# Maxima cut on GpSimd, fewer and longer blocks of weighings, and an earlier third factor in a one-core macaron block

### What is the reference?

```python
def ffn(x):                         # R = 16, hidden 1376
    gate = x @ gate_w.T + (x @ gate_a.T) @ gate_b.T
    up   = x @ up_w.T   + (x @ up_a.T)   @ up_b.T
    h = silu(gate) * up
    return h @ down_w.T + (h @ down_a.T) @ down_b.T

x = x + 0.5 * ffn(layernorm(x))
x = x + attn(layernorm(x))          # q, k with RoPE; softmax(q k^T / 4, causal) v; then Wo
x = x + 0.5 * ffn(layernorm(x))
```

### Which lines change?

There are three parts. GpSimd and no longer VectorE makes the two bf16 parts of the maxima; the join of the two halves stays on VectorE, and the row maxima have two buffers. The list of blocks goes from eight a group to six: units 4 and 5, and units 6 and 7, are now weighed together. To hold the exponentials, the units of at most 256 columns get tiles of their own, so that the ring of four serves the wide ones alone, and the waits of ScalarE go by the last use of each tile; room for this comes from the ring of pieces in the `Wo` stage, which goes from 8 to 7. And in the opening both parts of the third low-rank factor are made sooner, on ScalarE before the first products of the layer and on VectorE half a step earlier.

```diff
     def blocks(self, g):
-        return [[0], [1, 2, 3], [4], [5], [6], [7], [8], [9, 10, 11]]
+        return [[0], [1, 2, 3], [4, 5], [6, 7], [8], [9, 10, 11]]
...
-                at = sum(exps[:self.filled[last] + 1]) / sum(exps) + block_lag
+                at = sum(exps[:self.filled[last] + 1]) / sum(exps)
+                at += block_lag if self.units[last][1] == P * self.units[last][0] else plain_lag
...
+    def place_probs(self):
+        self.tile, self.weighed, last = {}, {}, {}
+        for g in range(NKV):
+            full = 0
+            for u, (_, _, w) in enumerate(self.units):
+                if w > 2 * P:
+                    tile = full % self.PROBS + (self.PROBS if g >= self.LATE else 0)
+                    full += 1
+                else:
+                    tile = 2 * self.PROBS + (w == P)
+                self.tile[g, u], self.weighed[g, u] = tile, last.get(tile, 0)
+                last[tile] = len(self.units) * g + u + 1
...
-                        if hh == 0:
-                            act.wait_ge(probs_free, NU * g + u + 1)
+                        if hh == 0 and plan.weighed[g, u]:
+                            act.wait_ge(probs_free, PROBS + plan.weighed[g, u])
...
-    def cut(self, dve, g, released):
...
+    def join(self, dve, g, released):
+        plan, rowmax = self.plan, self.rowmax[g % 2]
+        last = rowmax[:, 0:plan.RMAX].rearrange("p (h t) -> p h t", h=HPG)[:, :, QT // 2:QT]
+        dve.wait_ge(self.sm_free, released)
+        self.nc.vector.tensor_tensor(last, last, rowmax[:, plan.RMAX:plan.NS].rearrange("p (h t) -> p h t", h=HPG),
+                                     ALU.max).then_inc(self.m_step, 1)
+
+    def cut(self, pool, g):
+        nc, rowmax = self.nc, self.rowmax[g % 2]
+        pool.wait_ge(self.mT_ps, g)
+        pool.wait_ge(self.m_step, 2 * g + 1)
+        nc.gpsimd.tensor_copy(self.mparts[:, 0, :], rowmax[:, 0:self.plan.RMAX]).then_inc(self.m_step, 1)
+        pool.wait_ge(self.m_step, 2 * g + 2)
+        nc.gpsimd.tensor_tensor(self.mparts[:, 1, :], rowmax[:, 0:self.plan.RMAX], self.mparts[:, 0, :],
                                 ALU.subtract).then_inc(self.m_parts, 1)
...
+                if u == BANK // P and g + 1 < NKV:
+                    maxima.cut(pool, g + 1)
...
         merge.stack_a_high(act, 1)
+        merge.stack_a_high(act, 2)
...
-            if (t, at) == (0, 1):
-                merge.stack_a_high(act, 2)
...
+            if (t, at) == (0, 0.5):
+                merge.stack_a_low(dve, 2)
...
-            if (t, at) == (0, 1):
-                merge.stack_a_low(dve, 2)
...
-    RING = 8
+    RING = 7
...
-            for n in range(4, RING):
+            for n in range(4, RING + 1):
                 load_piece(n)
...
-            for n in range(9, 14):
+            for n in range(9, 13):
                 load_piece(n)
             store_last()
             store_recip(NKV - 1)
+            load_piece(13)
```

More of the change, by code:

```diff
@@ L584 @@
     WO_AT = 10
+    LATE = NKV // 2
     CC = E // P
@@ L616, in __init__ @@
         self.place_maxima()
+        self.place_probs()
         self.place_scores()
@@ L759, in __init__ @@
         self.ident = place_small("ident_bf", [P, P], BF16)
-        self.rowmax = place_small("rowmax", [P, plan.NS])
+        self.rowmax = [place_small(f"rowmax{n}", [P, plan.NS]) for n in range(2)]
         self.mparts = place_small("rowmax_parts", [P, MPART, plan.RMAX], BF16)
-        self.mT = place_small("rowmax_T", [MPART * plan.RMAX, P], BF16)
+        self.mT = [place(f"rowmax_T{n}", [MPART * plan.RMAX, P], BF16, at) for n, at in enumerate((38 * KB, 67 * KB + 256))]
         self.head_in = [sem(f"qk_in_head{hh}") for hh in range(HPG)]
@@ L798, in load_rows @@
         sp.dma_start(self.q[g % SLOTS][SROWS:MROWS, :, :].rearrange("p h t -> p (h t)"),
-                     self.mT[:]).then_inc(self.m_rows, 16)
+                     self.mT[g > 0][:]).then_inc(self.m_rows, 16)
     def constants(self, pool):
@@ L832, in reduce @@
         column, _, _, k0, keys = plan.spans[n]
-        scores, to = self.psum[:, bank, self.columns(n)], self.rowmax[:, column:column + 1]
-        if n == 0 and g:
-            dve.wait_ge(self.m_parts, g)
+        scores, to = self.psum[:, bank, self.columns(n)], self.rowmax[g % 2][:, column:column + 1]
+        if n == 0 and g > 1:
+            dve.wait_ge(self.m_parts, g - 1)
         if (g, n) == (0, 0):
@@ L849, in reduce @@
                                                 op0=ALU.add, op1=ALU.max, accum_out=to).then_inc(self.sm_free, 1)
-    def cut(self, dve, g, released):
-        nc, plan = self.nc, self.plan
-        last = self.rowmax[:, 0:plan.RMAX].rearrange("p (h t) -> p h t", h=HPG)[:, :, QT // 2:QT]
+    def join(self, dve, g, released):
+        plan, rowmax = self.plan, self.rowmax[g % 2]
+        last = rowmax[:, 0:plan.RMAX].rearrange("p (h t) -> p h t", h=HPG)[:, :, QT // 2:QT]
         dve.wait_ge(self.sm_free, released)
[L856 to L861, removed]
+        self.nc.vector.tensor_tensor(last, last, rowmax[:, plan.RMAX:plan.NS].rearrange("p (h t) -> p h t", h=HPG),
[7 more added lines that the diff above has]
+        nc.gpsimd.tensor_tensor(self.mparts[:, 1, :], rowmax[:, 0:self.plan.RMAX], self.mparts[:, 0, :],
                                 ALU.subtract).then_inc(self.m_parts, 1)
@@ L875, in copy @@
         act.wait_ge(self.m_rows, 16 * g)
-        self.nc.scalar.copy(self.mT[:], self.turned(bank)).then_inc(self.st_free, 1)
+        self.nc.scalar.copy(self.mT[g > 0][:], self.turned(bank)).then_inc(self.st_free, 1)
 class FirstLayer:
@@ L1122, in turn @@
                     heads.add_sine(pool, t - 1, c)
+            if (t, at) == (NGROUP - 1, MAXIMA_T_AT - 1):
+                maxima.cut(pool, 0)
             if (t, at) == (NGROUP - 1, 9):
@@ L1308, in turn @@
                     if (g, last) == (0, plan.NS - 1):
-                        maxima.cut(dve, 0, plan.NS)
+                        maxima.join(dve, 0, plan.NS)
             if t and at in (15.5, 16.5):
@@ L1422, in attention_to_end @@
         probs += [place(f"probs{PROBS + n}", [P, HPG, BANK], F32, late_probs + 8 * KB * n) for n in range(PROBS)]
+        probs += [place(f"short_probs{n}", [P, HPG, w], F32, at) for n, (w, at) in enumerate(((2 * P, 68 * KB),
+                                                                                                (P, 20 * KB)))]
         out = [place(f"ctx_out{n}", [P, T], F32, at * KB) for n, at in enumerate((38, 60))]
@@ L1439, in attention_to_end @@
         o_res = [place("o_res0", [P, TILES, E], F32, 120 * KB), place("o_res1", [P, TILES, E], F32, 52 * KB)]
[L1440 to L1443, removed]
+        r_ring = ring("recip_sb", F32, (30, 32, 34, 36, 26, 28, 24))
+        c_ring = ring("ctx_sb", F32, (128, 130, 132, 134, 44, 46, 42))
+        c_cut = ring("ctxT_low", F32R, (128, 130, 132, 134, 44, 46, 42))
+        c_top = ring("ctxT_high", F32R, (12, 14, 16, 18, 48, 50, 8))
         down_w = [place("ffn2_down" + part, [P, FC, E], F32R, at) for part, at in (("H", 0), ("L", DOWN))]
@@ L1456, in probs_tile @@
         def probs_tile(g, u):
-            return probs[u % PROBS + (PROBS if g >= LATE else 0)]
+            return probs[plan.tile[g, u]]
         def o_bank(t, j):
@@ L1993, in _ @@
                         if b == NS - 1:
-                            maxima.cut(dve, g + a, plan.after["span", g + a, b])
+                            maxima.join(dve, g + a, plan.after["span", g + a, b])
                     elif what == "stats":
```

### What did one profiled run look like?

How to read it: one execution, slowest core, us unless ns; L and a number is a source line. 1 busy time by engine, 2 the same in 40 slices (tenths; PEclk the granted TensorE clock), 3 DMA queues, 4 the chain that set the end, 5 groups by cost and what they waited for, 6 DMA issues and landing times.

```text
span 1353.3 us, 19574 instructions
## 1 busy us (share of the span) xinstructions
PE 1324.0 (98%) x7017; PEld 876.9 (65%) x7017; DVE 747.2 (55%) x1954; ACT 518.7 (38%) x992; POOL 287.0 (21%) x315
## 2 busy tenths in 40 slices
PE   5999999999999999999999999999999999999999
PEld 4788888888887653333333333334778888788886
DVE  6442634434356778888899999984622322322212
ACT  4322222212212135777777777776211211112111
POOL 1111142133124111333322122112011111111111
PEclk9899999999999999999999999999999999999999
DMA  6120113244013411432335344346660010200100
GB/s 213 63 76 36 62 30 115 93 190 144 1 49 83 101 39 27 72 56 53 56 58 74 73 126 67 56 117 209 210 220 0 35 60 0 93 1 0 62 1 31
DMA packets 95648, 103.28 MB, mean 76 GB/s; under 512 B 50640, under 2 KB 58832, under 8 KB 94784
## 3 DMA queue, kind: packets, MB, share of 16 engines
q1 hardware_dynamic: 92112, 101.68, 27.8%
q10 hardware_dynamic: 3440, 0.36, 0.2%
HBM read 67.08 MB, written 34.41 MB: 75 GB/s over the span
## 4 chain that ended last, share of the span: by engine, by line
PE 90%; DVE 6%; issue 3%; ACT 0%; DMA 0%; POOL 0%; POOLq 0%; DVEq 0%; ACTq 0%
PE psum L1869 18%; PE psum L1209 18%; PE psum L1185 9%; PE psum L1843 9%; PE psum L1753 9%; PE psum L1732 8%; PE psum L826 8%; PE psum L463 4%; PE psum L1467 3%; DVE masked_scores L847 2%; PE psum L340 1%; DVE rowmax L841 1%; PE psum L475 1%; PE psum L254 1%; PE psum L244 1%
## 5 line engine op out<-in xcount | busy, mean ns | idle before, releaser
L1902 ACT ACTIVATE probs<-psum 128x512 f32<-128x512 f32 (+1 forms) x608 | 304.6, 585 | 84.6 <-PE psum L1732 81.5
L847 DVE CUSTOM_DVE_ANT_0 masked_scores<-psum,mask 128x128 bf16<-128x128 f32 (+3 forms) x512 | 231.7, 483 | 37.8 <-PE psum L826 34.4
L826 PE MATMUL psum<-k_stack,q_stack 96*128 96x512 bf16 (+3 forms) x768 | 227.7, 328 | 4.9 <-DVE rowmax L847 2.2
L1732 PE MATMUL psum<-q_stack,k_stack 98*128 98x512 bf16 (+1 forms) x608 | 219.5, 371 | 0.3 <-ACT probs L1902 0.3
L841 DVE TENSOR_REDUCE rowmax<-psum 128x1 f32<-128x512 f32 x256 | 175.5, 686 | 5.7 <-PE psum L826 4.9
L1753 PE MATMUL psum<-probs,v_ones 128*32 128x512 f32 (+3 forms) x1536 | 150.6, 494 | 0.9 <-DMA v_ones<-values 0.5
L1686 POOL TENSOR_SCALAR_AFFINE_SELECT probs<-probs 128x512 f32<-128x512 f32 x128 | 82.0, 641 | 312.0 <-ACT probs L1902 312.0
L2075 DVE SCALAR_TENSOR_TENSOR ffn_hid<-ffn_hid,psum 128x512 f32<-128x512 f32 (+1 forms) x44 | 30.2, 686 | 188.0 <-ACT ffn_hid L1936 188.0
L1732 PEld LDWEIGHTS psum<-q_stack,k_stack 98*128 98x128 bf16 x608 | 56.9, 97 | 114.9 <-ACT probs L1902 81.6
L826 PEld LDWEIGHTS psum<-k_stack,q_stack 96*128 96x128 bf16 x768 | 72.2, 98 | 89.6 <-issue 18.6
L1692 POOL TENSOR_TENSOR ffn_hidL<-ffn_hid,ffn_hidH 128x512 fp32r<-128x512 f32 (+1 forms) x44 | 56.8, 1292 | 336.6 <-ACT ffn_hidH L1942 336.6
(11 more groups left out here) (157 smaller groups left out, 2570.5 us busy)
## 6 DMA issues: line engine op xcount, KB each, us to landing
q_stack<-q_parts SPq DMA_DIRECT2D x90, 128.0 KB, 4.5
q_parts<-parts SPq DMA_DIRECT2D x48, 128.0 KB, 1.8
ffn_x<-L_attn_x SPq DMA_DIRECT2D x4, 1024.0 KB, 6.1
ffn_res<-L_attn_x SPq DMA_DIRECT2D x4, 1024.0 KB, 8.4
x<-ffn_res SPq DMA_DIRECT2D x16, 256.0 KB, 2.1
context<-ctx_out SPq DMA_DIRECT2D x64, 64.0 KB, 2.6
o_res<-x SPq DMA_DIRECT2D x4, 1024.0 KB, 6.5
ctx_sb<-context SPq DMA_DIRECT2D x16, 256.0 KB, 6.6
```

Of the source, the lines that this page charges most:

```text
L826: self.nc.tensor.matmul(self.psum[:, bank, self.columns(n)], self.q[g % SLOTS][0:SROWS, hh, P * qt:P * qt + P], self.k[g % SLOTS][0:SROWS, ...
L847: self.nc.vector.tensor_tensor_reduce(out=self.unused[:, n % plan.SRING, 0:keys], in0=scores, in1=self.mask[:, BANK - keys:BANK], scale=1. ...
L1732: nc.tensor.matmul(st_tile(g, n), k[slot][0:MROWS, P * kt:P * kt + P], q[slot][0:MROWS, hh:hh + together, q0:q0 + w], start=True, stop=Tru ...
L1902: nc.scalar.activation(probs_tile(g, u)[:, hh:hh + together, 0:units[u][2]], st_tile(g, a), ACT.Exp, scale=DH ** -0.5).then_inc(st_free, 1)
```

### How fast was the old version?

| | |
|---|---|
| time, median of 3 runs | 1357.65 us |
| profiled execution | 1355.36 us, span 1353.3 us |
| busy in the span: TensorE, VectorE, ScalarE, GpSimd | 98%, 55%, 38%, 21% |
| chain that ended last | TensorE 90%, VectorE 6%, issue 3% |
| stretch 500 to 945 us (attention): TensorE, VectorE, ScalarE, GpSimd busy | 439.43, 382.84, 326.61, 105.73 us |
| weighing matmuls (L1753) | 1536, busy 150.6 us |
| TensorE idle before `row_max` (L826), ended by VectorE's maxima (L847, L841) | 2.2 and 1.8 us in all |
| the two small operations of `cut` on VectorE | 0.18 and 0.19 us a group |
| low part of the third factor on VectorE (L270) | starts at 32.09 us, takes 1.58 us |

### What was predicted before the run?

TensorE was taken to bound the attention. Saved block entrances 7.4 us, plus the opening 2.5, minus 1 for VectorE's ring running dry under longer blocks, gave 8.9 us, so 1348.7 us, range 1345.3 to 1352.8.

### Faster or slower?

The edit cost 2.0% of the run time.

The changed kernel takes 1384.07 us (median of 5 runs, 1383.39 to 1386.11) where the kernel before took 1357.33 us in the same runs: a ratio of 1.0202, 95% interval 1.0191 to 1.0213. It is about 27 us slower; the forecast was 1348.7 us and faster. The profiled execution of the changed kernel took 1386.11 us with a span of 1384.4 us, so the two traces differ by 31.1 us.

A forecast was written before the change was run, and what follows sets the result against it.

The forecast's parts named there:

- the cut on GpSimd: Attention: moving two operations of 0.18 and 0.19 us a group from VectorE to GpSimd takes nothing off the path; zero.
- TensorE sets the time: Attention: TensorE, busy 439 of 445 us, sets the time and hardly waits; VectorE, busy 383 us, isn't the limit.
- The six blocks: Attention: each merged pair of blocks saves one entrance of 0.23 us; two a group in 16 groups give 7.4 us.
- The strongest way to the other side: Attention: longer blocks starve VectorE by some 0.8 us a group, 13 us lost, time 1361 us; slower had chance 0.04.
- The opening: Opening: making the third factor's low part before removes TensorE's 2.22 us wait, perhaps with a higher clock; 2.5 us counted.
- The wait that took the place of the old one: Opening: hidden product, its cast and the down weight's cut move only about 1.8 us and become the new wait.

The follow-up runs named there:

- lighter exponentials: Changed kernel, GpSimd order mended, ScalarE's exponentials only on the first 256 of 512 columns in wide fills: 1352.57 us with six blocks, 1350.23 us with eight.

### Why was the prediction wrong?

**The main cause, the cut on GpSimd.** The prediction said that GpSimd has several microseconds between the join of the maxima and their turn, and counted zero for the move. This is the step that failed. It looked at who waits for the cut, and not at what stands behind the cut in GpSimd's queue. In five groups GpSimd also makes the sine product and the sum of a rotation, and the change put the cut ahead of them, though its join comes some 5 us after the sine product could start. In one such group GpSimd stood idle for 6.76 us, ScalarE waited 4.64 us for the rotated product with its exponentials behind it, and TensorE idled for 4.80 us and came back at half its clock. Four of the five groups grew by 6.2 to 7.5 us each, 28.0 us in all, of the 31.1 us between the two traces. Moved alone into the kernel before, the cut cost 25.8 us (1382.27 against 1356.44 us, measured on the same chip); in the full change, with nothing but the order on GpSimd mended, the time went from 1384 to 1355.38 us, and the four slow groups from 35.4 to 36.7 us each to 29.0 to 29.2 us.

**The speed of GpSimd is not the cause.** Its two operations take 0.21 and 0.24 us where VectorE took 0.18 and 0.19. The Trainium skill (GPSIMD Engine Reference, section Engine selection) advises VectorE for elementwise work and calls GpSimd about twice slower with two inputs; here the second operation, with two inputs, is 1.26 times as long. With the order on GpSimd mended, both stay on GpSimd and nothing is lost.

**"TensorE sets the time" was true of the late groups and too coarse for the others.** The prediction said that TensorE sets the time in the attention, from 439 busy of 445 us, so that work taken off VectorE is worth nothing. With eight blocks the late groups take 25.85 us whether the cut stands on VectorE or on GpSimd, so there VectorE's work is free, as forecast. In groups 2 to 5, with the cut on GpSimd in a good order and eight blocks, a group takes 28.5 to 28.6 instead of 29.2 to 29.3 us. Before, TensorE is 87.27 of 87.50 us busy in the last three of these groups, but its weight loads for the row maximum products wait 5.1 us for VectorE's maxima; afterwards they wait 0.5 us. So VectorE was on the path there, though TensorE looked busy. How much of this gain of 0.67 us is the cut's and how much that of the short units' own tiles and of the new order that goes with them, no run separates. The Trainium skill (Perfetto Trace Analysis, section Identifying the Most-Contended Engine) warns that matmul busy time is a poor measure of how close TensorE is to its best, because matmuls are pipelined; the trace agrees in so far as a TensorE that was 87.27 of 87.50 us busy did the same number of matmuls in 85.50 us.

**The six blocks.** The prediction priced the entrance of a block of weighings at 0.23 us. That was right where it stands: a merged pair takes 1.86 us instead of 2.09. That 32 saved entrances would come off the time, 7.4 us in all, was wrong. With the order mended, six blocks took 1355.38 us and eight 1350.91; 2.0 us of that lie in the attention. In the late groups, but for the one with the turn of Wo and the last, both are at 25.82 to 25.90 us: between longer blocks there are longer stretches of scores, in which ScalarE's 0.50 us an exponential is slower than TensorE's 0.44 us, its three banks fill, and TensorE waits; behind the block ScalarE idles for 1.47 us. With lighter exponentials six blocks came down to 25.64 us a group and eight stayed at 25.83, so ScalarE takes about 0.2 of the 0.46 us. The rest fits waits for VectorE's maxima that appear once ScalarE is lighter (0.24 us in one group); that is read from the trace and not separated by a run. Why six blocks cost 0.46 us more in groups 3 to 5 was not settled: neither a lighter ScalarE (28.79) nor a lighter VectorE (28.97) brings them to the 28.50 of eight.

**The strongest way to the other side** was named as longer blocks that starve VectorE, for 1361 us. The kernel did get slower, but neither by this mechanism nor by this size: with the order mended, six blocks, and VectorE's plain reductions cut to a quarter of their columns the late groups changed by 0.06 us only.

**The opening.** Making the third factor sooner was counted at 2.5 us. Between the two traces the first turn of the maxima came 1.7 us sooner, but the granted clock of the opening is 0.75 in some executions and 0.87 in others over the same 13.6 us, with the old opening as with the new; at equal clock 0.5 to 1.8 us were gained. The wait that took the place of the old one, for the cut of the down weight, was foreseen; it is 1.74 us long.

**A term that was not counted.** The first down product of the second feed-forward layer waits 2.2 us instead of 0.25, and behind it the clock is 0.61 for 4.40 us, in which an estimated 4.40 x 0.39 = 1.7 us are lost. The wait is 1.7 to 2.5 us in all six kernels with the ring of seven pieces in the `Wo` stage, and 0.27 us with only the cut moved and the ring kept at eight. Before as after, the product starts some 3.5 us after the first load of the down weight is issued, so it is this issue, behind the stores of the `Wo` stage, that came later; that the ring, and the later loads with it, cause it was not tested by itself.

### What carries over to other kernels?

Before an operation is moved to an idle engine, write down that engine's queue around the new place: an idle engine with a wait at the head of its queue is blocked for all that stands behind it, and what counts is the time until the next thing somebody else needs from it. Put the operation with the late operand behind the ones whose operands are early. And a saving on the busiest engine counts only as long as the engines that feed and empty its banks can keep its new rhythm: read their time for one tile in the stretch between two blocks, not their share of busy time.

### What was not expected of the hardware?

A wait of 4.80 us on TensorE cost at least 6.2 us, since the granted clock stood at 0.50 when work came back and was at 1.00 again only in the window from 662 us, some 4 us later. A wait of 1.63 us up to 22.16 us in the opening of the kernel before had no such effect (the granted clock over the next 1.84 us is 1.00), while the wait of 2.22 us up to 33.78 us was followed by a granted clock of 0.52 over 7.07 us. The length of a wait alone doesn't decide it: at the first down product of the second feed-forward layer a wait of 2.20 us was followed by a clock of 0.61 over 4.40 us in the changed kernel, and one of 2.54 us by 1.00 over 4.37 us with the order mended.

The groups 0 and 1 turned out to be paced by VectorE: with the order mended and its plain reductions cut to a quarter of their columns, the first two steps from turn to turn of the maxima fell by 2.67 and 2.38 us, while no later one fell by more than 0.13 us but the last, which fell by 0.46 us.
